# Embedding gathers issued one by one beside the projections, and the latents' values computed with head dimensions on partitions in a one-core language-model tower

## The diff under test

The four gathers of a sequence become four items GET of ORDER, each ahead of one of the projections Q 0, K 0, Q 1, K 1; each waits until TensorE has done the task before that projection. The indices get two buffers, so that IDX can stand earlier, and EMB moves one stage earlier. The eight latent-value matmuls of each tile leave pe_values. In their place LD multiplies the exponentials with a block of ones (the denominators, repeated over a head's 16 dimensions) and LV with the latents' values, four matmuls each with 32-column weights and 512 moving columns, head dimensions on partitions. VectorE takes the reciprocal of LD's 128x512 result and multiplies LV's with it into remT, which RO uses as it is. The transposes RT, their ScalarE copies and the latent part of OUT go.

```diff
-        TAKER = {"ET": "A", "ML": "A", "RT": "A", "RO": "D", "MT": "A", "WO": "D",
+        TAKER = {"ET": "A", "ML": "A", "LD": "D", "LV": "D", "RO": "D", "MT": "A", "WO": "D",
...
-            ("ET", 0, 1), ("ET", 1, 1), ("ML", 0, 0), ("OUT", 1, -1), ("RO", 0, -1),
-            ("S", 0, 0), ("G", 0, 1), ("RT", 1, -1), ("POOLX", 0, 1),
-            ("S", 1, 0), ("PK", 0, 1), ("Q", 0, 1), ("MT", 0, -1), ("RO", 1, -1), ("EMB", 0, 2),
-            ("S", 2, 0), ("K", 0, 1), ("WO", 0, -1), ("WO", 1, -1), ("MT", 1, -1), ("EMB", 1, 2),
-            ("S", 3, 0), ("Q", 1, 1), ("PV", 0, 1), ("WO", 2, -1), ("WO", 3, -1), ("EMB", 2, 2),
-            ("S", 4, 0), ("K", 1, 1), ("O", 0, 0), ("EMB", 3, 2), ("IDX", 0, 3), ("STATS", 0, 2),
+            ("ET", 0, 1), ("ET", 1, 1), ("ML", 0, 0), ("OUT", 1, -1), ("RO", 0, -1), ("IDX", 0, 3),
+            ("S", 0, 0), ("G", 0, 1), ("POOLX", 0, 1), ("EMB", 0, 2),
+            ("S", 1, 0), ("PK", 0, 1), ("GET", 0, 3), ("Q", 0, 1), ("MT", 0, -1), ("RO", 1, -1), ("LD", 0, 0), ("EMB", 1, 2),
+            ("S", 2, 0), ("LV", 0, 0), ("GET", 1, 3), ("K", 0, 1), ("WO", 0, -1), ("WO", 1, -1), ("MT", 1, -1), ("EMB", 2, 2),
+            ("S", 3, 0), ("GET", 2, 3), ("Q", 1, 1), ("PV", 0, 1), ("WO", 2, -1), ("WO", 3, -1), ("EMB", 3, 2),
+            ("S", 4, 0), ("GET", 3, 3), ("K", 1, 1), ("O", 0, 0), ("STATS", 0, 2),
             ("S", 5, 1), ("O", 1, 0), ("OUT", 0, 0),
             ("S", 6, 1), ("V", 0, 1), ("V", 1, 1), ("NORM", 0, 2),
             ("S", 7, 1), ("O", 2, 0),
             ("S", 8, 1), ("O", 3, 0),
-            ("S", 9, 1), ("V", 2, 1), ("V", 3, 1), ("RT", 0, 0), ("SPLIT", 0, 1),
+            ("S", 9, 1), ("V", 2, 1), ("V", 3, 1), ("SPLIT", 0, 1),
...
-        def gather_rows(pool, bb, t):
+        def gather_rows(pool, bb, par, t, m=None):
             if not (isinstance(bb, int) and bb == 0):
                 pool.wait_ge(s_h0, TS * bb + t - TS + 1)
             pool.wait_ge(s_idx, bb + 1)
+            if m is not None:
+
+                pool.wait_ge(s_misc, m.done(*m.next_task("GET", t)) - 1)
             stand(pool)
             nc.gpsimd.indirect_dma_start(
                 rows[:, t, :], None, ins["tok_table"],
-                bass.IndirectOffsetOnAxis(idx_now[:, t:t + 1], 0)).then_inc(s_rows[t], 16)
+                bass.IndirectOffsetOnAxis(idx_now[:, par, t:t + 1], 0)).then_inc(s_rows[t], 16)
...
-                    elif name == "IDX":
-                        for t in range(TS):
-                            gather_rows(pool, i + rel, t)
+                    elif name == "GET":
+                        gather_rows(pool, i + rel, (r + rel) % 2, k, m)
...
-            for p in range(NP + LP):
+            for p in range(NP):
...
-            elif name == "RT":
-                pe.wait_ge(s_rem, 2 * b + k + 1)
+            elif name in ("LD", "LV"):
+
+                pe.wait_ge(s_exp, 5 * b + 1)
+                for g in range(LP):
+                    vals = (bdO[:, :, :] if name == "LD" else bdL[par][:, g, :, :]).rearrange("p j d -> p (j d)")
+                    mm = nc.tensor.matmul(bank[32 * g:32 * g + 32, :], vals, PL[:, g, :], start=True, stop=True)
+            elif name == "RO":
+                if k == 0:
+                    pe.wait_ge(s_mD, m.out_before("LV", 0))
                 for t in range(2):
-                    mm = nc.tensor.transpose(bank[:, t * P:(t + 1) * P], rem[:, k, t, :], c_ident)
-            elif name == "RO":
-                pe.wait_ge(s_mA, m.out("RT", k) if (name, k) == ("RO", 1) else m.out_before("RT", k))
-                for t in range(2):
-                    mm = nc.tensor.matmul(bank[:, t * D:(t + 1) * D], remT[:, t, :], wro[:, :], start=True, stop=True)
+                    mm = nc.tensor.matmul(bank[:, t * D:(t + 1) * D], remT[:, (2 * k + t) * P:(2 * k + t + 1) * P], wro[:, :],
+                                          start=True, stop=True)
...
                 chain(dve, nc.vector.reciprocal(rc[:, :, :].unsqueeze(3), O[:, :, :, HD:OW]), base)
-                nc.vector.tensor_tensor(rem[:, k, :, :].rearrange("p t (h d) -> p t h d", d=HD), O[:, :, H:, 0:HD],
-                                        rc[:, :, H:].unsqueeze(3).to_broadcast([P, 2, LH, HD]), ALU.mult).then_inc(s_rem, 1)
...
+            elif name == "LD":
+                nc.vector.reciprocal(rcL[:, :], bank[:, :]).then_inc(s_mD, 1)
+            elif name == "LV":
+                dve.wait_ge(s_mD, m.out("LD", 0))
+                nc.vector.tensor_tensor(remT[:, :], bank[:, :], rcL[:, :], ALU.mult).then_inc(s_mD, 1)
```

More of the change, by code:

```diff
@@ L136, in tower @@
         seg_all = sb("seg_all", [P, TS, SEQS])
-        idx_now = sb("idx_now", [P, TS], I32)
-        seg_now = sb("seg_now", [P, TS])
+        idx_now = sb("idx_now", [P, 2, TS], I32)
+        seg_now = sb("seg_now", [P, 2, TS])
         mhalf = sb("mhalf", [P, 1])
         mx = sb("mx", [P, 2, LH])
-        rc = sb("rc", [P, 2, H + LH])
+        rc = sb("rc", [P, 2, H])
         sg = sb("sg", [P, 2, 2, 2 * H])
@@ L215, in tower @@
         bdK = [sba(f"bdK{j}", [P, LH, NL]) for j in range(2)]
-        bdL = [sba(f"bdL{j}", [P, LP, 2, OW]) for j in range(2)]
+        bdL = [sba(f"bdL{j}", [P, LP, 2, HD]) for j in range(2)]
+        bdO = sba("bdO", [P, 2, HD])
+        rcL = sba("rcL", [P, S])
         mxL = sba("mxL", [P, TS, H])
@@ L227, in tower @@
         PL = sba("PL", [P, LP, S])
-        rem = sba("rem", [P, 2, 2, LD])
         loc = sba("loc", [P, 2, 2, D])
-        remT = sba("remT", [P, 2, P])
+        remT = sba("remT", [P, S])
         r2 = sba("r2", [P, 2, D])
@@ L315, in tower @@
         s_O = sem("s_O")
-        s_rem = sem("s_rem")
         s_mix = sem("s_mix")
@@ L408, in out_before, with out_of_before, next_task @@
                 return self.before[e] - min(later)
+            def out_of_before(self, name, k):
+                return self.n0 - min(len(ts) - [x[:2] for x in ts].index((name, k)) - 1 for ts in (self.prev, self.other))
+            def next_task(self, name, k):
+                at_ = [x[:2] for x in ORDER].index((name, k))
+                return next(x[:2] for x in ORDER[at_:] if x in self.tasks)
             def free(self, eng, name, k):
@@ L580, in _ @@
             for t in range(TS):
-                gather_rows(pool, 0, t)
+                gather_rows(pool, 0, 0, t)
             power0(pool, 0, 0)
             for t in range(TS):
-                gather_rows(pool, 1, t)
+                gather_rows(pool, 1, 1, t)
             def iteration(i, r):
@@ L620, in act_item @@
                     if not (isinstance(b, int) and b == 0):
-                        act.wait_ge(s_PV, TS * b)
+                        act.wait_ge(s_misc, m.out_of_before("LV", 0))
                     nc.scalar.activation(PL[:, :, :], S_ps[:, :, :], ACT.Exp).then_inc(s_exp, 1)
@@ L639, in act_item @@
                 nc.scalar.activation(peak[:, 0:S], bank[:, :], ACT.Copy).then_inc(s_mA, 1)
-            elif name == "RT":
-                nc.scalar.activation(remT[:, :, :].rearrange("p t n -> p (t n)"), bank[:, 0:2 * P], ACT.Copy).then_inc(s_mA, 1)
             elif name == "MT":
@@ L814, in pe_values @@
                         x = 2 * t + a
[L815 to L823, removed]
+                        if x >= back:
+                            mm = nc.tensor.matmul(O_ps[W * a:W * (a + 1), t % 2, 2 * OW * p:2 * OW * (p + 1)],
+                                                  PT[:, p, x - back, W * back:W * (back + 1)],
+                                                  bdV[par][:, x - back, p, :, :].rearrange("p j d -> p (j d)"),
+                                                  start=back == 1 or x == 0, stop=back == 0)
             mm.then_inc(s_PV, 1)
@@ L846, in pe_item @@
                     mm = nc.tensor.transpose(bank[:, t * P:(t + 1) * P], mp[:, t, :], c_ident)
-            elif name == "RT":
-                pe.wait_ge(s_rem, 2 * b + k + 1)
-                for t in range(2):
-                    mm = nc.tensor.transpose(bank[:, t * P:(t + 1) * P], rem[:, k, t, :], c_ident)
-            elif name == "RO":
-                pe.wait_ge(s_mA, m.out("RT", k) if (name, k) == ("RO", 1) else m.out_before("RT", k))
-                for t in range(2):
-                    mm = nc.tensor.matmul(bank[:, t * D:(t + 1) * D], remT[:, t, :], wro[:, :], start=True, stop=True)
+            elif name in ("LD", "LV"):
[6 more added lines that the diff above has]
+                    pe.wait_ge(s_mD, m.out_before("LV", 0))
+                for t in range(2):
+                    mm = nc.tensor.matmul(bank[:, t * D:(t + 1) * D], remT[:, (2 * k + t) * P:(2 * k + t + 1) * P], wro[:, :],
+                                          start=True, stop=True)
             elif name == "MT":
@@ L1064, in chain @@
             dve.wait_ge(s_v, base + CH["n"])
[L1066 to L1070, removed]
         def dve_split(dve, pieces, m_, left, base):
@@ L1103, in dve_item @@
             elif name == "OUT":
```

(24 more changed lines are left out.)

## The computation

```python
out = tok_table[x] + pos_table[...] + seg_table[seg]; out *= sqrt(256)      # gather of 512 rows of 1 KB for each sequence
h = h + attn(layernorm(h))
# in attn: 16 local heads of 16 (window 64), and 8 latent heads of 16 over 64 pooled latents
lsc = einsum('bhsd,bhnd->bhsn', GQ, GK) / 4;  lsc = where(lmask, lsc, -inf)
lp  = softmax(lsc, axis=-1)                     # exp / sum over the 64 latents
rem = einsum('bhsn,bhnd->bhsd', lp, GV)
rem = rem.transpose(0, 2, 1, 3).reshape(B, S, 128) @ r_out_w
out = (gl * local + gr * rem) @ w_out           # gl, gr: sigmoid gates per head
h = h + experts(layernorm(h))
```

## The kernel as it stood

| what | value |
|---|---|
| median of 3 runs | 3187.93 us (3184.92 to 3192.18) |
| the profiled execution, its time and its span | 3200.23 us, 3198.4 us |
| busy: TensorE / VectorE / ScalarE / GpSimd | 2834.6 / 1800.0 / 1091.3 / 751.2 us |
| mean granted clock of TensorE over the span | 0.933 |
| one attention iteration (start of the transpose at 1283.74 us to the same at 1345.19 us) | 61.45 us |
| last score fill of the attention phase begins | about 2018 us |
| stage 5 of the scores (L780), 32 matmuls of 32 rows x 128 columns, from start to end of the stage in that iteration | 1309.79 to 1315.01 us |
| stages 1 and 2 (L765), 32 matmuls of the same shape, at granted clock 1.00 | 1.06 us |
| values of one tile (L821), 64 matmuls, at granted clock 1.00 | 2.06 us |
| a score fill with maximum (L730 + L797) at clock 1.00 / behind stage 5 | 0.63 + 1.12 us / 1.07 + 2.01 us |
| the even and odd value projections (L893), 32 matmuls, V 2 and 3 / V 0 and 1 | 2.23 us / 2.87 us |

### Profiler output for the unedited kernel

One profiled execution on the slowest core, in us unless ns is written; L12 is line 12 of the kernel. 1 busy time (PEld: TensorE's weight loads), 2 busy tenths in 40 slices (PEclk: granted clock), 3 DMA queues, 4 the chain that ended last, 5 costly groups with the idle time before them and its releaser, 6 DMA issues. The chain is left out here.

```text
span 3198.4 us, 82866 instructions
## 1 busy us (share of the span) xinstructions
PE 2834.6 (89%) x32904; PEld 1906.5 (60%) x32904; DVE 1800.0 (56%) x5503; ACT 1091.3 (34%) x1898; POOL 751.2 (23%) x998
## 2 busy tenths in 40 slices
PE   2899989989999989989989999539999999999998
PEld 1566656666666666666666666416666566666666
DVE  4555555555555555555555555577576675666720
ACT  0333233333323323332333333114334343343433
POOL 1012111111211111121112110013443544434443
PEclk9899999899989989998999999759999999999999
DMA  2001000000000000010001000100111101111020
GB/s 65 13 16 27 16 15 22 22 16 15 28 16 15 22 22 15 15 27 18 15 19 25 15 22 9 42 14 27 60 32 61 63 28 63 35 54 64 28 66 27
DMA packets 51568, 93.71 MB, mean 29 GB/s; under 512 B 7980, under 2 KB 36728, under 8 KB 51096
## 3 DMA queue, kind: packets, MB, share of 16 engines
q0 software_dynamic: 18432, 50.36, 5.7%
q1 hardware_dynamic: 32792, 38.52, 3.6%
HBM read 55.29 MB, written 33.55 MB: 28 GB/s over the span
## 5 line engine op out<-in xcount | busy, mean ns | idle before, releaser
L978 PE MATMUL S_ps<-hT,w 128*128 128x512 f32 x1024 | 476.7, 612 | 14.6 <-ACT hT L687 12.1
L991 PE MATMUL O_ps<-w,hid 128*128 128x256 f32 x2048 | 460.3, 379 | 0.0
L991 PEld LDWEIGHTS O_ps<-w,hid 128*128 128x128 f32 x2048 | 383.0, 190 | 62.5 <-issue 15.3
L1095 DVE TENSOR_REDUCE mxL<-S_ps 128x16 f32<-128x2048 f32 x128 | 293.3, 2292 | 182.8 <-PE S_ps L797 182.7
L505 POOL TENSOR_TENSOR dm<-mv 128x2 f32<-128x2 f32 x64 | 18.8, 294 | 1572.4 <-DVE ve L1190 1572.4
L658 ACT ACTIVATE bdV<-M_ps 64x256 f32<-64x256 f32 x256 | 98.9, 386 | 804.3 <-PE M_ps L893 802.7
L625 ACT ACTIVATE PT<-S_ps 128x2048 f32<-128x2048 f32 x128 | 240.4, 1878 | 278.6 <-PE S_ps L765 278.6
L821 PEld LDWEIGHTS O_ps<-bdV,PT 128*64 128x64 f32 x7680 | 294.7, 158 | 65.6 <-issue 62.0
L978 PEld LDWEIGHTS S_ps<-hT,w 128*128 128x128 f32 x1024 | 189.0, 193 | 221.3 <-issue 210.4
L821 PE MATMUL O_ps<-bdV,PT 128*64 128x34 f32 x7680 | 311.6, 243 | 10.4 <-issue 8.1
L698 ACT ACTIVATE hid<-S_ps,b 128x512 f32<-128x512 f32 x256 | 175.3, 687 | 422.6 <-PE S_ps L978 397.7
(11 more groups left out here) (237 smaller groups left out, 4473.4 us busy)
## 6 DMA issues: line engine op xcount, KB each, us to landing
h_rows<-h SPq DMA_DIRECT2D x64, 256.0 KB, 2.1
w<-in_w SPq DMA_DIRECT2D x16, 1024.0 KB, 5.8
rows<-in_tok_table,idx_now POOLq DMA_INDIRECT x128, 3.6
out_rows<-orow,idx_cur POOLq DMA_INDIRECT x128, 2.4
PT<-in_tables SPq DMA_DIRECT2D x1, 1024.0 KB
b<-in_b SPq DMA_DIRECT2D x8, 128.0 KB, 4.7
hrow<-h_rows,idx_next POOLq DMA_INDIRECT x64
hrow<-h_rows,idx_cur POOLq DMA_INDIRECT x64
```

The lines of the kernel that those rows point to most:

```text
L978: mm = nc.tensor.matmul(S_ps[:, m % 2, 0:GT * P], w1[:, c, m * P:(m + 1) * P], hT[g % 2][:, c, :], start=c == 0, stop=c == KC - 1)
L991: mm = nc.tensor.matmul(O_ps[:, q % 2, 0:D], hid[:, m, q * P:(q + 1) * P], w2[:, m, :], start=m == 0, stop=m == FC - 1)
L1095: nc.vector.tensor_reduce(mxL[:, k - 6, :], S_ps[:, :, :].rearrange("p g (h n) -> p (g h) n", n=P), AX.X, ALU.max, negate=True).then_inc(s ...
```

## Measured

Run time went down by 3.7%.

The changed kernel takes 3072.39 us (3065.96 to 3073.93), the kernel before 3188.49 us in the same comparison: ratio 0.9632, 95% interval 0.9614 to 0.965, so 3.7% faster. The forecast was 2960 us with a range up to 3080 us; the time lies inside the range near its slow end, the sign held, and the size was nearly twice too large (227 us forecast, 116 us measured).

What follows compares the result with a forecast made beforehand. TensorE was taken to bound the attention phase. Per iteration, -8.0 us (gathers) - 1.7 (latents' part, net) + 1.6 (waits) + 1.0 (stall coming back) = -7.1 us, times 32 iterations -227 us: 2960 us, range 2900 to 3080.

Steps and rivals of the forecast that it cites:

- What the gathers give back per iteration: Per iteration: 4.1 us in score stage 5, 2.0 in the values behind, 1.3 in the next fill, 0.6 in V 0 and 1.
- a remainder: Part of the gathers' stall returning, above all from the last gather, running into tile 0's values: 1 us allowed.
- the place: Gathers starve TensorE of instructions in score stage 5, with many short ones, but should not beside few, long projection matmuls.
- The prediction's other half: In score stage 5 the gathers starve TensorE of instructions; 32 matmuls take 5.2 us there against 1.06 us elsewhere.
- The low clock: Behind the stage 5 stall the granted clock is 0.50 (1.2 GHz); the next values take 3.63 us instead of 2.06.
- What the latents' part removes: Value matmuls of 3.3 us an iteration, 0.4 already counted, and two RTs, about 0.8 us with the wait beside them.
- What it adds: LD and LV with columns tiled, 1.0 us each, 2.0 us in all; waits of 1.6 us counted besides.
- The wait of K 0 for the reciprocal's bank: VectorE's reciprocal of 512 elements, near 3.1 us, holds a bank of M_ps; K 0 waits about 1 us.
- a new wait on the maximum of stage 6: A new wait in the attention phase for stage 6's maximum, costing 0.6 us an iteration.
- The multiplication: The sum of -7.1 us an iteration taken times 32 iterations, giving -227 us.
- The slower end: LD and LV column tiles run one after the other, adding 6 us an iteration; stall merely moves; near 3320 us; slower 0.07.

## Afterwards

### Why the prediction was right in sign and wrong in size

**Main cause of the outcome.** The gain comes from issuing the four gathers of a sequence apart instead of in one row; with that part of the change alone the kernel took 0.9439 of the time before (5.6% less), and the iteration fell from 61.5 to 54.91 us. The other part, latents' values with head dimensions on partitions, gives back 1.76 us of that: with both, the iteration is 56.67 us. That is 1.6% by the profiled spans (3069.9 against 3022.2 us) and 2.0% by the ratios (0.9632 / 0.9439).

**What the gathers give back per iteration: right.** The prediction had 8.0 us for the end of the stall in score stage 5 and of the low clock behind it, less 1 us for a remainder, 7.0 us in all. Measured with this part alone: 61.5 - 54.91 = 6.6 us. In the kernel after, the stage's matmuls take 1.17 us and the granted clock there is 1.00.

**Why they give it back: wrong.** The prediction held the place responsible: beside few, long matmuls the gathers should do no harm, beside many short ones they should. With the gathers spaced but issued right beside the short matmuls of stages 5 to 8, plain iterations took 56.69 us, the same as after the change (56.67 us). With all four in a row ahead of the projection Q 1 the kernel took 0.988 of the time before instead of 0.963, with "issue" idle on TensorE, over the whole run, of 24.8 us in the scores of stage 4 and of 8.8 us in the long matmuls of the projections. So the row is the cause. Each of these two kernels ran once. The place still sets the size: beside Q 1 the row cost about 2.9 us a plain iteration, beside stage 5 it cost 6.6 us, and that difference stays open. So does the reason why TensorE stands still during a row: the trace says only that it waited for nothing that the profile shows. The prediction's other half, that its instructions come late, would fit, but no run isolated it. The trace has a DMA queue named instruction; in the iteration of before whose stage 5 runs from 1309.79 to 1315.01 us it moved one packet ahead of the stage and nothing from 1309.6 to 1318 us. So no such transfer was under way in the idle pieces, and whether one was held back the trace doesn't show.

**The low clock.** TensorE first had the idle pieces of stage 5, then the granted clock was 0.50, so 1.2 GHz, for 10.2 us in most iterations before; with gathers spaced, only the start of the phase and some iterations at the loop's jump show such a stretch: 41 us in the attention phase against about 290 us. In each of the kernels run it stood behind a stall and went with it.

**What the latents' part removes: mis-sized.** The prediction took off 3.3 us of value matmuls (less 0.4) and 0.8 us of transposes, as if TensorE's work set every stage. From stage 5 to stage 9 it didn't: VectorE's maximum of 2.29 us and the score fill that can't overlap it set the pace once the stall was gone. With value matmuls of two tiles left out, 1.28 us of work, the kernel ran 0.9446 against 0.9439 of the time before, and stages stayed 4.22 us apart. In the timelines of a plain iteration with and without this part, only these stretches shrink: stage 4 to 5 by 0.47 us (values of tile 0), 6 to 7 by 0.42 us (VectorE no longer forms the latents' product, 0.42 us, ahead of its maximum), 9 to 0 by 0.42 us (one transpose). Sum 1.3 us, where 3.7 us had been taken off. The sign of this was in the trace of before. Timeline of TensorE in an iteration without gathers, starts of the stages 7, 8 and 9:

```profile
1931.30 0.63 PE L730 MATMUL S_ps<-band,identb 64*64 64x512 bf16 x8 [1.17 <-DVE mxL L1095]
...
1935.52 0.63 PE L730 MATMUL S_ps<-band,identb 64*64 64x512 bf16 x8
...
1939.74 0.63 PE L730 MATMUL S_ps<-band,identb 64*64 64x512 bf16 x8
```

They are 4.22 us apart, as they are with the value matmuls gone; in the iteration with the stall they are too (1325.10, 1329.32 and 1333.54 us). TensorE's work and VectorE's maximum filled the same 4.22 us, so ahead of the stages 8 and 9 no wait was to be seen until the work went.

**What it adds: nearly right.** LD and LV were put at 1.0 us each, on the guess that tiles of 32 columns run side by side as tiles of 32 rows did; they took 1.07 us each. A projection's two 512-column matmuls took 1.98 us and four tiled ones 1.07 us, so 0.27 us for each instead of 0.99 us. The Trainium skill, "TensorEngine Tiling (Array Packing)", section "Theoretical Speedup", gives up to 4x for a dimension of at most 32; the trace agrees, with 3.7 times (0.99 / 0.27). The wait of K 0 for the reciprocal's bank was put at 1 us and is 1.01 us; with a copy in its place the plain iteration was 1.08 us shorter. The forecast's 0.6 us for a new wait on the maximum of stage 6 is about the 0.74 us seen ahead of stage 7, but that wait was 1.16 us with the gathers' part alone, and three others of 0.56 to 0.61 us, ahead of stages 6, 8 and 9, took the place of removed work. Together: +1.01 (LD) + 2.07 (LV and the wait for the reciprocal) - 1.31 = +1.77 us an iteration, against 1.76 us between the two kernels' iterations; the prediction had about -0.1.

**The multiplication: too large.** The sum was taken times 32: 7.1 x 32 = 227 us, where the profiled spans differ by 3198.4 - 3069.9 = 128.5 us. By the 31 distances from one exp of the latents' scores to the next, 21 plain ones gave 4.6 us each (in the mean 61.29 against 56.67 us), 97.0 us in all. The six at the loop's jump gave 3.4 us each, 20.2 us, as such an iteration exceeds a plain one by 4.5 us after and by 3.2 us before. The first gave 4.8 us. The third from the end gave 2.4 us. The last two lost 3.8 us: these iterations issue no gathers, so there was no stall to remove (54.67 and 53.36 us before, 56.34 and 55.52 us after), and the latents' part costs there as elsewhere. The other 7.8 us lie ahead of the first exp and behind the last.

**The slower end.** It needed the column tiles of LD and LV to run one behind the other, about 6 us an iteration; with 1.07 us for four it didn't come. Its 3320 us doesn't follow from its terms either: no gain from the gathers, 1.7 us saved, 1.6 us of waits and the 6 us make 5.9 us an iteration, near 3377 us.

### What to carry to other kernels

Spread indirect gathers over the iteration (here some 4 us or more apart), and look at the engine that has nothing to do with them: pieces of "issue" idle on TensorE during a row of gathers, and a low granted clock behind them, cost 6.6 us of 61.5. Before counting removed work of the busiest engine as gain, ask for each stage what would end it last with that work gone; here a 2.29 us maximum on VectorE stood right behind, and two thirds of the 3.7 us counted as removed turned into waiting. Test the parts of a change one by one and together: here they don't add, and the gathers' part alone was faster than both.

### What the runs showed of the hardware

- A row of four indirect gathers of 128 rows of 1 KB, issued within about 5 us, leaves TensorE idle in pieces of up to 1.15 us; the same gathers some 4.4 us apart leave none in plain iterations, even beside 32-row matmuls of 128 columns.
- VectorE's reciprocal costs by the element: 351 ns for 32, 451 ns for 48 and 3350 ns for 512 elements per partition, so about 6.2 ns for each further element, against 692 ns for a whole 512-element product. The Trainium skill, "VectorE: DVE Perf Modes", section "First, the fixed hardware budget", says that the reciprocal is an iterated divide with a repeat count of 8; the three durations fit a cost that repeats for each element, and no run here shows the count.
